# A running count of selected experts, updated one iteration later on VectorE, with the slot instructions behind the gate's shift

## The edit

The update of `macc` moves from the end of iteration n, where it added `sel` (bf16) of tile n-3, into the middle of iteration n+1, where it adds `self32`, the same numbers in fp32, of the same tile. There it stands behind the group steps and before the rotation of q. The three slot instructions of the tile before, which stood between the attention's and the gate's small instructions, now stand behind `lsh`, the gate's logits less their maximum. As before, 15 updates are made; the last tile needs none.

```diff
@@ VectorE, step(n, live) @@
                     for h in range(2):
                         r = slice(SEQ * h, SEQ * h + SEQ)
                         dve.reduce_max(mx1[r, :], B5[r, r], AX.X).then_inc(S["mx1_done"], 1)
-                if live(4):
-                    slots_products(n - 4)
                 if live(0):
                     dve.wait_ge(S["mx1_done"], 2 * a + 2)
                     dve.tensor_scalar(nmx1[:], mx1[:], -ASCALE, None, ALU.mult).then_inc(S["nmx1_done"], 1)
...
                 if live(3):
                     dve.wait_ge(S["gate_done"], d + 1)
                     dve.reduce_max(lmx[:], B6[:, 0:E], AX.X).then_inc(S["lmx_done"], 1)
-                if live(4):
-                    slots_sums(n - 4)
                 if live(3):
                     dve.wait_ge(S["lmx_done"], d + 1)
                     dve.tensor_scalar(lsh[:], B6[:, 0:E], lmx[:], None, ALU.subtract).then_inc(S["lsh_done"], 1)
                 if live(4):
+                    slots_products(n - 4)
+                    slots_sums(n - 4)
                     slots_whole(n - 4)
...
                     ln_step4(0, n + 1, xn1, "xn1_done")
+                if live(4):
+                    dve.wait_ge(S["pre_done"], n - 3)
+                    dve.tensor_tensor(macc[:], macc[:], self32[:], op=ALU.add).then_inc(S["macc_done"], 1)
                 if live(1):
                     dve.wait_ge(S["q_done"], b + 1)
                     rope(B6, qr, qs, b, "qs_done")
...
                     dve.tensor_tensor(slotE[:], B7[:, 0:E], base_e[:], op=ALU.add).then_inc(S["slotE_done"], 1)
-                    if d < T - 1:
-                        dve.tensor_tensor(macc[:], macc[:], sel[:], op=ALU.add).then_inc(S["macc_done"], 1)
                 if drain(n, 2):
                     shared_sum(INLOOP + 1)
```

## What the kernel has to compute

```python
x = x + self_attention(layernorm(x))
x = x + cross_attention(layernorm(x), ctx, positions)      # 32 heads of 8
xt = layernorm(x)                                          # 2048 tokens x 256
scores = softmax(xt @ gate_w.T)                            # 2048 x 16
group_scores = scores.reshape(T, 4, 4).max(axis=-1)
...                                                        # keep the two best groups, zero the others
w, eidx = top_k(masked, 4)
w = w / (w.sum(-1, keepdims=True) + 1e-20)
out = sum over the chosen experts e of w[e] * (swiglu(xt @ up[e].T) @ down[e].T)
out = out + swiglu(xt @ shared_up.T) @ shared_down.T
```

## The kernel as it stood

| what | value |
|---|---|
| median of 3 runs | 678.63 us (673.74 to 679.85) |
| the profiled execution's own time | 679.73 us |
| its span | 677.9 us |
| mean granted TensorE clock | 0.919 of full speed |
| TensorE matmuls busy | 555.5 us (82%) |
| VectorE busy | 370.8 us (55%) |
| GpSimd busy | 275.2 us (41%) |
| ScalarE busy | 253.2 us (37%) |
| the chain that ended last, by engine | TensorE 67%, VectorE 12%, DMA queue 6%, DMA 5%, ScalarE 4%, GpSimd 1% |
| the chain, line L952 (`macc`) | 3% |

### Its profile

The page is one execution under the profiler, slowest core; times in us unless marked ns, Lnnn a source line. Parts: engine busy times, 40 slices in busy tenths (PEclk is TensorE's granted clock), DMA queues, the critical chain, the costliest instruction groups (busy, mean ns, idle before and its releaser), DMA issues.

```text
span 677.9 us, 17929 instructions
## 1 busy us (share of the span) xinstructions
PE 555.5 (82%) x6298; PEld 439.2 (65%) x6299; DVE 370.8 (55%) x1306; ACT 253.2 (37%) x707; POOL 275.2 (41%) x274
## 2 busy tenths in 40 slices
PE   2078988988898889887887877769999999999950
PEld 1067777877687768776766766546666666666630
DVE  4567778777877787688875554212232323332215
ACT  2444354345435543534323530223333333333310
POOL 1412252345225523533444323135555555555640
PEclk9589889998999899879987888989999999999975
DMA  8520122213211321222225101575656666556549
GB/s 265 178 83 21 54 94 69 59 64 93 66 59 66 94 61 56 73 86 70 92 67 178 35 24 52 133 131 91 105 96 98 101 103 98 96 96 106 93 82 337
DMA packets 63412, 64.85 MB, mean 96 GB/s; under 512 B 16240, under 2 KB 57456, under 8 KB 63216
## 3 DMA queue, kind: packets, MB, share of 16 engines
q1 hardware_dynamic: 48608, 43.55, 21.6%
q0 software_dynamic: 14448, 19.31, 17.9%
q10 hardware_dynamic: 288, 1.05, 0.5%
HBM read 35.66 MB, written 28.23 MB: 94 GB/s over the span
## 4 chain that ended last, share of the span: by engine, by line
PE 67%; DVE 12%; SPq 6%; DMA 5%; issue 4%; ACT 4%; POOL 1%; DVEq 0%; POOLq 0%
PE scores L1329 12%; PE scores L1338 12%; PE scores L1128 7%; PE bank L1068 5%; PE bank L1189 5%; PE bank L1056 4%; PE scores L1082 3%; DVE macc L952 3%; PE scores L1345 2%; PE bank L1138 2%; PE scores L1106 2%; PE bank L1116 2%; DVE mS L958 2%; PE bank L1233 2%; PE bank L1248 1%
## 5 line engine op out<-in xcount | busy, mean ns | idle before, releaser
L1329 PE MATMUL scores<-up_s,xn1T 128*128 x316 | 106.9, 461 | 0.7 <-ACT xn1T L642 0.7
L462 POOL DMA_INDIRECT routed<-xrow,sloti x64 | 62.9, 983 | 73.4 <-DVE sloti L801 53.9
L1338 PE MATMUL scores<-down_s,xn2T 88*128 x316 | 90.2, 409 | 2.4 <-DVE cosT L1024 1.6
L487 POOL DMA_INDIRECT acc<-cosT,sinT x40 | 62.4, 1559 | 72.8 <-DVE cosT L1024 62.6
L449 POOL TENSOR_TENSOR kT<-kr,ks 128x256 f32<-128x256 f32 x16 | 11.6, 726 | 172.0 <-DVE ks L965 172.0
L487 POOL DMA_INDIRECT acc<-cosT,probT x39 | 60.6, 1554 | 43.1 <-DVE cosT L1024 36.8
L1338 PEld LDWEIGHTS scores<-down_s,xn2T 88*128 88x128 f32 x316 | 54.3, 191 | 22.0 <-issue 16.1
L1128 PE MATMUL scores<-xn3T_all,sup_s 128*128 128x128 f32 x384 | 60.9, 328 | 7.1 <-DVE saT L809 7.1
L1329 PEld LDWEIGHTS scores<-up_s,xn1T 128*128 128x128 f32 x316 | 54.0, 191 | 17.8 <-issue 1.1
L1128 PEld LDWEIGHTS scores<-xn3T_all,sup_s 128*128 128x128 f32 x384 | 57.5, 239 | 9.6 <-DVE saT L809 7.5
L650 ACT ACTIVATE xn2T<-scores 88x256 f32<-88x256 f32 x79 | 30.0, 379 | 74.4 <-PE scores L1345 74.4
(11 more groups left out here) (206 smaller groups left out, 1169.4 us busy)
## 6 DMA issues: line engine op xcount, KB each, us to landing
up_s<-in_upw SPq DMA_DIRECT2D x16, 352.0 KB
sinT<-routed SPq DMA_DIRECT2D x40, 136.5 KB, 2.5
probT<-routed SPq DMA_DIRECT2D x39, 136.5 KB, 2.6
acc<-zeros SPq DMA_DIRECT2D x34, 128.0 KB
down_s<-in_downw SPq DMA_DIRECT2D x16, 176.0 KB
routed<-pad SPq DMA_DIRECT2D x17, 136.5 KB, 3.2
ctxV<-in_ctxT SPq DMA_DIRECT2D x32, 64.0 KB, 2.2
xn3T_all<-acc SPq DMA_DIRECT2D x4, 512.0 KB, 6.4
```

The costliest lines, as they stand in the source:

```text
L462: pool.indirect_dma_start(routed, bass.IndirectOffsetOnAxis(ap=sloti[:, k:k + 1], axis=0), xrow[:], None).then_inc(S["scattered"], 16)
L487: pool.indirect_dma_start(acc[k % 2], bass.IndirectOffsetOnAxis(ap=xg[k][:, D:D + 1].bitcast(I32), axis=0), y[k], None, compute_op=ALU.add ...
L1329: last = pe.matmul(SB[0][:, 0:2 * INTER], xgT[:, h * P:h * P + P], up_s[:, bass.ds(e, 1), h, :].rearrange("p a n -> p (a n)"), start=h == ...
L1338: last = pe.matmul(SB[1][:, 0:D], aT[:, h, :], down_s[:, bass.ds(e, 1), h, :].rearrange("p a n -> p (a n)"), start=h == 0, stop=h == 1)
```

## A guess before measuring

VectorE and TensorE hand work to each other in the tile loop, with TensorE waiting for `lsh` behind the update. Thirteen savings of 1.49 us make 19.4; 678.6 - 19.4 = 659.2 us; predicted 659.5, range 655 to 665.

## Timing with the edit

Faster: a run takes 4.4% less time than it did.

| | before | after |
|---|---|---|
| median | 679.12 us (4 runs) | 647.56 us (4 runs, 645.34 to 651.22) |
| profiled execution, its own time | 679.73 us | 645.34 us |
| span | 677.9 us | 643.5 us |
| mean granted TensorE clock | 0.919 | 0.958 |

The ratio is 0.9557, with a 95% interval of 0.9485 to 0.9629. Part of the difference between the two mean clocks says little about the time: the trace before has a stretch at half clock from 17 to 39 us that the trace after lacks, and yet the `kblk` product at 70.02 us there starts at 69.73 after. The same kernel with a bf16 operand in the update took as long as the kernel after, at a mean clock of 0.940.

A forecast was written before the change was run, and what follows sets the result against it.

The forecast's parts named there:

- That the update waits for GpSimd, and does not compute: Count update in the 128-token tile loop: its 1.51 us is waiting for GpSimd's 1.89 us `kblk` product, in 13 runs.
- That the fp32 operand may free it of the wait: Count update in its new place: one operand becomes fp32, which may end the wait altogether; no separate size given.
- The size of the saving in one iteration, 1.49 us, and its count, 13: From `xn3T` copy's end to `lsh`'s end: 2.70 us falls to 1.21, saving 1.49 us thirteen times, 19.4 us.
- That this is the whole sum: Whole kernel: the saving on the path to `lsh` is all that changes, 678.6 - 19.4 = 659.2 us.
- That the slot instructions count for little: Path before `lsh`: slot instructions leave it too, but little counts, since `lsh` then waits for the gate's matmul.
- the 1.1 us that the prediction expected: Slots behind `lsh`: ready only about 1.1 us earlier, not 1.5; the scatters behind them have room.
- The way to slower, that the update waits for GpSimd's scatters in its new place: Before q's rotation: scatters delay rotation and scores 1.8 us in 13 iterations, about 683 us; slower by over 1% 0.02.

## Afterwards

### Why the gain was larger than the prediction

The main cause of the gain: in its old place the update, an instruction with two inputs in SBUF, waited until GpSimd's 1.89 us `kblk` product ended, 1.51 us instead of 0.17, in 13 iterations, and TensorE waited with it for 2.17 us; and those pauses made TensorE's granted clock fall from 2.4 to 1.2 GHz for some 3 us in most iterations. The change ends the wait and shortens the pause to 0.68 us, and most of the falls go with it. One instruction of no use with two inputs in SBUF, put back into the old place of the kernel after, took it from 647.6 to 678.7 us, all the way to where it had been.

- **That the update waits for GpSimd, and does not compute.** Right. It ended with GpSimd's product, and in the new place it takes 0.17 us. The Trainium skill ("SBUF — State Buffer", section "Who interferes with whom") says that a VectorE instruction with two SBUF inputs contends with a GpSimd instruction that reads SBUF, and one with at most one SBUF input, outside certain fast modes, does not. The runs agree: with both inputs in SBUF 1.51 us beside the product, with one in PSUM 0.16 us, and reductions with a single SBUF input an unchanged 0.40 us.
- **That the fp32 operand may free it of the wait.** Wrong, though no term of the sum hung on it. With the fp32 operand in the old place the update still took 1.51 us and the kernel 679.1 us; with the bf16 operand in the new place the kernel took 648.0 us. Where the inputs lie counted, not whether they were bf16 or fp32.
- **The size of the saving in one iteration, 1.49 us, and its count, 13.** Right. The distance from the `xn3T` copy to `lsh` is 1.21 us after and was 2.70, and iterations in which the clock does not fall went from 21.73 to 20.24 us. TensorE's waits for `lsh` fell by 18.9 us; 19.4 were forecast.
- **That this is the whole sum.** This step failed. The prediction took 678.6 - 19.4 = 659.2 us and so TensorE's work as of fixed length; it put the clock at nothing without a reason. The trace before had nine falls between 60 and 320 us, eight of them with a pause of 2.17 us, and an iteration with one took 1.6 us more; the iterations of 23.3 us instead of 21.73 were there to be seen. The trace after has one. The missing term, 679.1 - 647.6 - 19.4 = 12.1 us, is about eight falls of 1.6 us. That the pause is what brings them is shown by the kernel before with matmuls of no use in the pause: the update and its 1.51 us stayed, no fall came between 60 and 320 us, and the time was 661.4 us, a ratio of 0.9783 (0.9736 to 0.9830). In the reverse, 1.38 us of work with one input in the old place of the kernel after brought the falls back: 673.6 us, where the work by itself comes to 13 x 1.23 = 16 us, or 664.
- **How pauses and falls go together.** Pauses of 2.17 us brought falls in seven of nine iterations, pauses of 0.68 us in one of nine, filled pauses in none. The Trainium skill ("TensorE: Matmul & The Clock Gate", section "HAM oscillation — how this bites in real kernels") describes a kernel in which waits between groups of matmuls halve the clock again each time. The runs agree in kind; that kernel's waits are about 3 to 5 us long, and here pauses of 2.17 us and, rarely, of 0.68 us had a fall behind them.
- **That the slot instructions count for little.** Right as far as it was tested: moved alone, with the update still in front of them, they left the time at 678.9 us, a ratio of 1.0012 (0.9976 to 1.0047). What their move adds to that of the update is open. In its old place the first of them, with both inputs in SBUF, would meet GpSimd's product in the update's stead; by an estimate from the trace after that would cost 0.8 to 0.9 us of the 1.49 us in each iteration. Counted from the `xn3T` copy the slots are ready 0.7 us earlier and not the 1.1 us that the prediction expected, in part because this product now takes 0.45 us.
- **The way to slower, that the update waits for GpSimd's scatters in its new place.** It did not come: the update ran within a scatter and took 0.16 or 0.17 us.

What stays open: why some pauses of 2.17 us bring no fall (two of nine steps in the trace before) and a few of 0.68 us do (one in each of the two traces). The runs show the share, not the rule. Open is also what moving the update without the slot instructions would give.

### What to carry to other kernels

When a VectorE instruction takes many times what its neighbours of the same size take, look at where it ends: if that is the end of a GpSimd instruction, in every iteration, count its inputs in SBUF, and move it to where no long GpSimd product runs beside it, or give it one input in PSUM. Then ask which instruction stands next in line there, for the wait can pass to it. When a pause of TensorE is taken away, price the clock as well: compare iterations with and without a fall of the granted clock in the trace before, and add what the falls cost to what the pause costs. Here that was 12 us beside 19.

### What the runs showed of the hardware that was not expected

- A sum of 128x16 numbers on VectorE took 1.51 us beside GpSimd's product with bf16 or fp32 inputs alike, and 0.16 us beside the same product when one input was in PSUM.
- GpSimd's scatters (0.98 us each) did not hold the same instruction: 0.16 us.
- In the kernel after, the product of the slot instructions (`ehot` and `slotE`, both in SBUF) now meets the end of `kblk` and takes 0.45 us instead of 0.23. Behind `lsh` TensorE does not wait for it.
- Not every instruction on one large SBUF tile goes free: in the trace before, the normalisation `xn<-xres,mv,rstd` (a 128x256 tile and two numbers per partition) took 0.80 us at 203.33, beside GpSimd's sum `kT` (203.25 to 203.98), and 0.41 us at 201.49, with GpSimd idle.
- Work of no use on TensorE made the kernel faster: eight matmuls in each of 12 pauses took the time from 677.7 to 661.4 us.
